# A key stack of 64 rows by five groups, and four transfers into the block diagonal in place of eight

**Profiler page.** How to read it: one execution, slowest core, us unless ns; L and a number is a source line. 1 busy time by engine, 2 the same in 40 slices (tenths; PEclk the granted TensorE clock), 3 DMA queues, 4 the chain that set the end, 5 groups by cost and what they waited for, 6 DMA issues and landing times.

```text
span 212.1 us, 6904 instructions
## 1 busy us (share of the span) xinstructions
PE 204.3 (96%) x1589; PEld 191.7 (90%) x1589; DVE 181.0 (85%) x1147; ACT 169.0 (80%) x554; POOL 149.3 (70%) x255
## 2 busy tenths in 40 slices
PE   7898999999999999999999999999999999998984
PEld 8877989999999999999999999999999999987972
DVE  4547798989979797979989797979899797999893
ACT  2548979898979888888979798888889698887721
POOL 6125018298896969697896969696987969697870
PEclk9999999999999999999999999999999999999998
DMA  5624363838373564637384645536283746442101
GB/s 134 148 68 116 65 192 76 226 66 236 68 218 92 157 161 120 189 89 216 60 233 82 195 115 154 152 106 199 55 245 72 205 106 174 98 125 65 46 5 46
DMA packets 41580, 27.45 MB, mean 129 GB/s; under 512 B 8513, under 2 KB 39898, under 8 KB 41562
## 3 DMA queue, kind: packets, MB, share of 16 engines
q1 hardware_dynamic: 40922, 26.81, 48.3%
q10 hardware_dynamic: 640, 0.43, 0.8%
HBM read 10.06 MB, written 1.43 MB: 54 GB/s over the span
## 4 chain that ended last, share of the span: by engine, by line
PE 82%; DVE 5%; POOL 4%; SPq 3%; ACT 2%; issue 2%; DMA 1%; POOLq 0%; DVEq 0%
PE main_ps L974 15%; PE main_ps L976 15%; PE probsT_ps L956 14%; PE pa L946 9%; PE score_ps L1010 8%; PE pb L1038 4%; PE pb L1050 3%; PE pa L1066 2%; SPq L378 2%; PE main_ps L891 2%; POOL rnorm L511 2%; PE pa L886 2%; PE pa L1058 2%; DVE junk L734 1%; PE probsT_ps L886 1%
## 5 line engine op out<-in xcount | busy, mean ns | idle before, releaser
L629 ACT ACTIVATE probs<-score_ps,negmax 128x124 f32<-128x124 f32 x320 | 92.2, 399 | 2.1 <-DVE negmax L799 1.9
L734 DVE CUSTOM_DVE_ANT_0 junk<-main_ps,probs 128x124 f32<-128x124 f32 x320 | 77.7, 280 | 2.0 <-PE main_ps L976 1.5
L974 PE MATMUL main_ps<-main_rhs,probsT 124*128 124x137 f32 x320 | 64.3, 282 | 0.7 <-DVE small L736 0.6
L976 PE MATMUL main_ps<-main_rhs,probsT 124*128 124x137 f32 x320 | 63.3, 279 | 0.0
L511 POOL TENSOR_TENSOR rnorm<-clamped,exponent 128x20 f32<-128x20 f32 x15 | 53.1, 3543 | 1.1 <-DVE clamped L719 1.1
L799 DVE TENSOR_REDUCE negmax<-score_ps 128x4 f32<-128x496 f32 x80 | 53.0, 663 | 0.0
L597 ACT ACTIVATE probsT<-probsT_ps 124x512 f32<-124x512 f32 x80 | 49.7, 621 | 4.0 <-PE probsT_ps L956 3.9
L974 PEld LDWEIGHTS main_ps<-main_rhs,probsT 124*128 124x128 f32 x320 | 49.0, 190 | 1.8 <-issue 1.4
L976 PEld LDWEIGHTS main_ps<-main_rhs,probsT 124*128 124x128 f32 x320 | 48.7, 188 | 0.0
L956 PE MATMUL probsT_ps<-ident_sb,probs 128*124 128x128 f32 x320 | 48.0, 272 | 0.0
L956 PEld LDWEIGHTS probsT_ps<-ident_sb,probs 128*124 128x124 f32 x320 | 38.4, 139 | 5.8
(11 more groups left out here) (162 smaller groups left out, 320.5 us busy)
## 6 DMA issues: line engine op xcount, KB each, us to landing
main_rhs<-g_stage SPq DMA_DIRECT2D x16, 660.0 KB, 4.1
vrep<-vip_d SPq DMA_DIRECT2D x13, 320.0 KB, 3.5
k_diag<-k_stack SPq DMA_DIRECT2D x60, 48.0 KB, 2.2
ctxT_sb<-ctxT SPq DMA_DIRECT2D x16, 124.0 KB, 3.3
k_diag<-k_stack SPq DMA_DIRECT2D x60, 32.0 KB, 2.0
xT_sb<-xT SPq DMA_DIRECT2D x16, 80.0 KB, 2.5
xn_sb<-xn SPq DMA_DIRECT2D x15, 80.0 KB, 2.3
out<-out_sb SPq DMA_DIRECT2D x15, 80.0 KB, 3.7
```

Of the source, the lines that this page charges most:

```text
L629: last = act.activation(probs[p][:, h, :], score_ps[(p * G + g) % 2][:, j * TOK:j * TOK + T], ACT.Exp, bias=negmax[p][:, h:h + 1])
L734: dve.tensor_tensor_reduce(junk[:, 2 * r + a, :], u, probs[wb][:, h, :], 1.0, 0.0, ALU.mult, ALU.add, norm2[wb][:, h:h + 1])
L974: pe.matmul(main_ps[r][:, 0:MAIN], probsT[mp][:, 2 * r, :], blk[:, RW - MAIN:RW], start=True, stop=True)
L976: pe.matmul(main_ps[r][:, MAIN:2 * MAIN], probsT[mp][:, 2 * r + 1, :], blk[:, 0:MAIN], start=True, stop=True).then_inc(s_main, 1)
```

**Starting point.**

| | value |
|---|---|
| time, median of 3 runs | 213.53 us (213.47 to 214.19) |
| span of the profiled execution | 212.1 us |
| TensorE busy | 204.3 us, 96% |
| VectorE busy | 181.0 us, 85% |
| ScalarE busy | 169.0 us, 80% |
| GpSimd busy | 149.3 us, 70% |
| copies to the key stack | 15, 496 ns each |
| transfers from stack to diagonal | 120, 2.2 us (48 KB) and 2.0 us (32 KB) from issue to landing |

**Task.**

```python
q = heads(hidden_states @ W_q)
k_t = heads(text_ehs @ W_k)
v_t = heads(text_ehs @ W_v)
scores_t = jnp.einsum('bhsd,bhtd->bhst', q, k_t) * attn_scale
probs_t = jax.nn.softmax(scores_t, axis=-1)
text_out = jnp.einsum('bhst,bhtd->bhsd', probs_t, v_t)
k_ip = heads(ip_ehs @ W_k_ip)
attn_scores = jnp.einsum('bhsd,bhnd->bhsn', q, k_ip) * attn_scale
qsem = _l2norm(jnp.einsum('bhst,bte->bhse', probs_t, text_ehs))
sem = jnp.einsum('bhse,bne->bhsn', qsem, _l2norm(ip_ehs))
probs_ip = jax.nn.softmax(attn_scores + SEM_SCALE * sem, axis=-1) * spatial_mask[None, None, :, None]
ip_out = jnp.einsum('bhsn,bhnd->bhsd', probs_ip, v_ip)
out = (text_out + ip_out) @ W_out + b_out + residual
```

**Change tried.** The stack has 64 rows by five groups in place of 128 rows by three column blocks. ScalarE writes it in two copies, one from rows 0 to 63 of `pa` with the even groups, one from rows 64 to 127 with the odd groups. Each head's 16 rows go to the diagonal in one transfer with all five groups, so there are four transfers per element. One semaphore per buffer counts them, and the first group's scores wait for all four. In the first window the store of `kip_d` is issued behind the four transfers.

```diff
-        k_stack = sb("k_stack", [128, KT, TOK])
+        k_stack = sb("k_stack", [64, G, TOK])
...
-        s_kd_even = two(sem, "s_kd_even")
-        s_kd_odd = two(sem, "s_kd_odd")
+        s_kd = two(sem, "s_kd")
...
-                    for odd in range(2):
-                        if odd == 1 and w == 0:
-                            sp.wait_ge(s_kip, 2)
-                            sp.dma_start(kip_d, kip_split[:, :, :, :].rearrange("t h d a -> t (h d a)")).then_inc(s_kip_out, 16)
-                        for j in range(HG):
-                            lo = 64 * odd + 16 * j
-                            sp.dma_start(k_diag[n][32 * j:32 * j + 32, j, KT * odd:KT + (G - KT) * odd, :].bitcast(F32),
-                                         k_stack[lo:lo + 16, 0:KT - odd, :].unsqueeze(1).broadcast_to(
-                                             [16, 2, KT - odd, TOK])).then_inc((s_kd_even, s_kd_odd)[odd][n], 16)
+                    for j in range(HG):
+                        sp.dma_start(k_diag[n][32 * j:32 * j + 32, j, :, :].bitcast(F32),
+                                     k_stack[16 * j:16 * j + 16, :, :].unsqueeze(1).broadcast_to(
+                                         [16, 2, G, TOK])).then_inc(s_kd[n], 16)
+                    if w == 0:
+                        sp.wait_ge(s_kip, 2)
+                        sp.dma_start(kip_d, kip_split[:, :, :, :].rearrange("t h d a -> t (h d a)")).then_inc(s_kip_out, 16)
...
-                wait(act, s_kd_even[p], 64 * (i + p))
-                wait(act, s_kd_odd[p], 64 * (i + p))
-                act.activation(k_stack[:, :, :].rearrange("r k t -> r (k t)"), pa[:, 0:KT * TOK],
+                wait(act, s_kd[p], 64 * (i + p))
+                act.activation(k_stack[:, 0:KT, :].rearrange("r k t -> r (k t)"), pa[0:64, 0:KT * TOK], ACT.Copy)
+                act.activation(k_stack[:, KT:G, :].rearrange("r k t -> r (k t)"), pa[64:128, 0:(G - KT) * TOK],
                                ACT.Copy).then_inc(s_kst03, 1)
...
-                            wait(pe, s_kd_even[p], 64 * (i + p))
+                            wait(pe, s_kd[p], 64 * (i + p))
                             wait(pe, s_qst03, b + 1)
-                        if g == 1:
-                            wait(pe, s_kd_odd[p], 64 * (i + p))
```

**Outcome.** Slower: a run takes 1.5% more time than it did.

The changed kernel took 216.67 us (median of 6 runs, 215.92 to 218.53) against 213.86 us for the kernel before (median of 6 runs, 213.26 to 214.48). The ratio is 1.0148 with a 95% interval of 1.010 to 1.0196: slower by 2.8 us, and above the range that was given (212.9 to 214.6 us).

A forecast was written before the change was run, and what follows sets the result against it. It took TensorE to bound the middle of the run. Its sum was 213.5 + 0.3 (longer stack-copy wait) - 0.3 (transfer wait gone) + 0.1 = 213.6 us, range 212.9 to 214.6 us.

The forecast's parts named there:

- What bounds the kernel: Middle of the run, 92 to 122 us: TensorE's work alone is the chain; other changes count only through TensorE's waits.
- The transfers: Four of eight issues per element removed: queue free some 2.3 us sooner, worth nothing mid-run; the larger four land in time.
- The delay of ScalarE: Second stack copy, 256 columns, on ScalarE: about 0.27 us added, scaled by columns from 0.39 us for 384.
- The slack: Fourth scores product, 0.32 us after the exponentials end: the delay takes 0.27, so TensorE loses 0 to 0.05 us per element.
- the 0.1 us in its sum: Last term of the sum, +0.1 us; TensorE's loss was put at 0 to 0.05 us per element, below 0.7 over 14.
- The start of the run: First waits of TensorE: 0.23 us for the stack copy grows about 0.3, 0.32 us for odd groups' transfers goes; they cancel.
- The strongest way to slower: Second copy costs nearer 0.4 us with hand-over, fourth scores product stalls 0.1 us in 14 elements: 215.0 us; slower, chance 0.17.
- the likelier one: Whole kernel within 0.5%, chance 0.73: forecast 213.6 us, with TensorE losing 0 to 0.05 us per element.

**Why the prediction was wrong.**

**The main cause.** The kernel became slower by 2.8 us (2.5 us in the four runs of six whose clock did not fall) because the second ScalarE copy reads from row 64. ScalarE then starts neither that copy nor the exponentials behind it early, so the pair holds ScalarE for 0.90 us where the single copy held it for 0.39 us. This delay is too long for what follows: over 14 elements TensorE's scores products come 2.86 us later in the profiled execution than in that of the kernel before. With that copy reading from row 0 and all else as in the change, the pair held ScalarE for 0.66 us and the kernel took 213.70 us beside 214.19 us for the kernel before. With the pair of copies in the kernel before, and its eight transfers left as they were, and the single copy kept in the first window alone, it took 217.20 us beside 214.19 us.

**How the delay reaches TensorE.** The loss of 0.2 us per element is not simply the wait of the fourth scores product, though that is 0.2 us too. This product needs the exponentials and waits 0.2 us for them. In the two elements after the first it loses them (0.3 us each). In the nine in the middle of the run it costs nothing, because the kernel before waited nearly as long, 0.17 us, for VectorE's copy of `oT` just behind that product, and this wait is gone: from the third product to the fifth both kernels take 4.57 us. There the loss stands behind the fifth product, where the stretch to the next element's first grows by 0.12 to 0.14 or by 0.29 to 0.40 us, by turns. GpSimd waits for ScalarE too, and about 0.5 us later one of its instructions falls on the VectorE instruction that writes the small tile `guard`, which then lasts 0.27 or 0.37 us in place of 0.11 us; TensorE's weight loads, which had 0.24 us and more in hand against VectorE, now wait for it and are 0.10 to 0.14 us behind. The other 0.2 to 0.3 us of the larger losses come just ahead of the next projections, and what brings them is open. This path is read from the traces: the long `guard` is in all three profiled kernels that have the pair with row 64 in the later windows, and in none of the other four. No experiment kept `guard` short with that pair in place, so the path is argued, where the row of the second copy as its source is shown.

**What bounds the kernel.** The prediction said that TensorE alone is the chain in the middle of the run, and that only a wait of TensorE counts. The first half is too strong: that chain hides the short waits of TensorE's weight loading for VectorE, 0.17 us at 101.47 us of the kernel before, so VectorE was close to bounding it as well. The second half held, but a wait counts only as far as a later one doesn't take it back. Busy shares hardly show the change (TensorE 96% before and after).

**The transfers.** It said that four transfers in place of eight free the queue but are worth nothing in the middle, and that they land in time. That held: the four issues take 2.56 us in place of 5.10 us, and with the four transfers and only the first copy the kernel took 213.90 us beside 214.23 us, a ratio of 0.9982 (0.997 to 0.9993).

**The delay of ScalarE: the step that failed.** It put the second copy at 0.27 us of added hold, scaled by columns from the single copy (0.39 us times 256/384 is 0.26 us). The delay was 0.51 us. The 0.27 us had two assumptions in it: that the second copy starts 0.10 us before the first one ends, and that the exponentials start 0.10 us before the second ends. Neither is true of a copy that reads from row 64. With row 0 for both, the added hold was 0.27 us and the time 213.70 us where 213.6 us had been forecast, so the estimate was right for the kernel that it silently described.

The trace of the kernel before held the warning. In the first window ScalarE copies 32 rows of the same PSUM tile at a time into the diagonal, at rows 0 and 32. They start at 8.76 and 9.37 us with a duration of 586 ns: no overlap, whereas in the row of five copies from 16.36 to 16.95 us, all from row 0, each begins 0.10 to 0.15 us before the end of the one ahead. The Trainium skill, in "ScalarE: Activation LUTs", section "What ACT_TABLE_LOAD costs", says that back-to-back activations overlap by about 93 ns. The traces agree for copies that start at the same row (0.10 us between the two copies from row 0) and disagree where the start row changes (none), so there the measurement decides.

**The slack.** The prediction named the fourth scores product as the tightest consumer, with 0.32 us between the end of the exponentials and the weight load. It didn't take off the hand-over from ScalarE to TensorE, which the rows of the change put at 0.05 to 0.06 us. So about 0.26 us could be used. The stack copy also started 0.05 us sooner behind TensorE (an idle time of 0.57 us in place of 0.63). This gives the wait of that product: 0.51 - 0.26 - 0.05 = 0.20 us, where the trace has 0.19 us. It does not give the loss per element, which comes out alike only on average: the prediction followed the delay to this one consumer, and not through GpSimd and VectorE, which it leaves out. It also counted what was left of the slack (0.32 - 0.27 = 0.05 us) as a possible loss of up to 0.05 us per element, though a margin is no loss; the 0.1 us in its sum has no other ground.

**The start of the run.** A longer wait of about 0.3 us for the stack copy and the end of the 0.32 us wait for a transfer were to cancel. The first was right, 0.78 us of idle weight loading in place of 0.44 us. The second went, but it was worth about 0.6 us: 0.56 us of idle weight loading before, and 13.63 us in place of 14.24 us to the second product of the second element with the four transfers and one copy. By these numbers the start gains some 0.3 us where the clock doesn't fall, and 2.86 - 0.3 us is near the 2.5 us of those runs.

In two of six runs TensorE also worked at the lower of its two clocks, 1.2 GHz, for some 3 us right behind the longer wait (seen in the one that was profiled, with a mean granted clock of 0.84 from 20 to 30 us). Those two took 218.4 and 218.5 us beside 215.9 to 216.9 us for the other four. With two copies in the first window alone, five of ten runs had a mean clock of 0.992 and took 215.4 to 215.8 us, and the other five, at 0.995 to 1.0, took 213.8 to 214.9 us. Over all experiments, a mean clock of 0.992 or less is in 11 of 30 runs of the kernels that make TensorE wait longer for the stack copy in the first window (idle weight loading of 0.6 to 0.8 us in their traces), and in none of 46 runs of those that don't, the kernel before among them. So the longer wait goes with the fall of the clock. Why it falls in some runs and not in others, and why it costs 2.1 us in the change and 1.1 us with the pair in the first window alone, stays open.

**The other side.** The strongest way to slower was near the mark: a copy without hand-over overlap, and a stall of the fourth product in each of 14 elements. It was priced at 0.4 us of delay and 0.1 us of stall, 215.0 us. The delay was 0.51 us, and with 0.20 us per element the same sum gives 216.4 us, as the runs without the low clock took. That the stall and the loss per element are both near 0.2 us is luck, since in the middle of the run the stall was made up and the loss came behind the next product. The case should have carried more weight than 0.17, since the likelier one left a margin of only 0.05 us.

**What to carry to other kernels.**

Price an added instruction by its hold, from its start to the start of the next one, and take that from neighbours with the same row ranges; its duration or its column count hides an overlap that may not be there. Where a bottleneck engine has a slack of some tenths of a microsecond behind another engine, take the hand-over off first, and treat a margin of some hundredths per element as a coin toss. A wait that appears in the table of waits is not yet a loss: compare the distance between two fixed points behind it in both traces, and follow the delayed engine's other consumers too. Here the four transfers saved were worth 0.3 to 0.4 us and the split of the copy cost about 3 us.

**What the runs showed of the hardware.**

- ScalarE starts a copy or the exponentials behind it about 0.10 us before the end of the one ahead when both start at row 0 (0.39 us of hold for 0.48 us of duration, with 64 rows as with 128). Into or out of a copy that reads from row 64 it doesn't: 0.50 us of hold for 0.48 us, and 0.40 us for 0.38 us. Altering only the row that the PSUM side starts at, with the stack side at row 0 in both, switches this. Whether it is the start row or the PSUM rows 64 to 127 as such was not told apart; the 32-row copies at rows 0 and 32 speak for the start row.
- Halving the rows of a copy doesn't shorten it: 64 by 384 took 485 ns and 128 by 384 took 491 ns.
- VectorE's instruction that writes `guard` took 0.11 us in the kernel before (median). In the change it lasted 0.27 or 0.37 us in ten of 15 elements, each time ending about 0.05 us after a GpSimd instruction that ran at the same time. In three others it met the same instruction and stayed at 0.11 to 0.12 us, so meeting it is not enough.
- Four transfers of 80 KB landed in 2.6 us each, eight of 48 and 32 KB in 2.2 and 2.0 us, and the issue of one took about 0.6 us in both.
- After a wait of 0.78 us in the first window, TensorE's mean granted clock was 0.84 over the stretch from 20 to 30 us in the profiled run of the change, and 0.83 in that of the two copies with eight transfers, but 1.00 in that of a third kernel with a wait of 0.77 us. Half of the ten runs of this third kernel had a mean clock of 0.992 and took about 1.1 us more than the other half.
